# Query projection as one run of matmuls, score maxima interleaved with the output projection

## The edit

TensorE's body i computes the projection of the queries of chunk i+1 without score matmuls between its parts; only the small matmuls that spread the softmax sums stand in it. The 16 groups of score matmuls then alternate with the output projection of the first two token tiles of chunk i-1. VectorE normalises the attention output before the 16 maxima instead of among them. ScalarE and GpSimd have their orders changed to go with this. The 34 weight units are dealt out as 5, 6, 6, 6, 6, 5 instead of 6, 6, 6, 6, 5, 5. At the beginning the keys' factors are computed ahead of the queries', the first chunk of x comes in two halves, the gate and up weights are loaded later, the value product moves into body 0, and the maxima of the weights are spread over bodies 0 and 1.

```diff
-    UNITS_OF = (0, 6, 6, 6, 6, 5, 5, 0)
+    UNITS_OF = (0, 5, 6, 6, 6, 6, 5, 0)
...
@@ TensorE, body(i)
+                        if i >= 1:
+                            q_product(i + 1, 16, 36)
+                            spread_sums(i - 1, 0)
+                            spread_sums(i - 1, 1)
+                            q_product(i + 1, 36, 42)
+                            spread_sums(i - 1, 2)
+                            spread_sums(i - 1, 3)
+                            q_product(i + 1, 42, 48)
+                    else:
+                        for hg in range(HG):
+                            spread_sums(i - 1, hg)
                     pe.wait_ge(qs_dma[i % 2], STACK * (i // 2 + 1))
                     for n in range(TC * HG):
                         max_scores(i, n)
-                        if i < last:
+                        if i == 0:
                             q_product(i + 1, 16 + n * 2, 18 + n * 2)
-                        if i >= 1 and n in (8, 9, 11, 12):
-                            spread_sums(i - 1, (8, 9, 11, 12).index(n))
-                    if i >= 1:
-                        out_product(i - 1, 0, 1, 0, 2)
+                        elif n >= 4:
+                            t, kt = divmod(n - 4, KT)
+                            if t < 2:
+                                out_product(i - 1, t, t + 1, kt, kt + 1)
                     max_transposed(i)
                     if i >= 1:
-                        out_product(i - 1, 0, 1, 2, KT)
-                        out_product(i - 1, 1, 3)
+                        out_product(i - 1, 2, 3)
...
@@ VectorE, body(i)
                     if i >= 1:
                         sums(i - 1, 0)
+                        sums(i - 1, 1)
+                        for hg in range(HG):
+                            o_norm(i - 1, hg)
                     for n in range(TC * HG):
                         maximum(i, n)
-                        if i >= 1 and n == 1:
-                            sums(i - 1, 1)
-                        if i >= 1 and n in (9, 10, 12, 13):
-                            o_norm(i - 1, (9, 10, 12, 13).index(n))
+                        if i >= 1 and n in (11, 15):
+                            x_out(i - 1, (n - 11) // 4)
...
                     if i >= 1:
-                        x_out(i - 1, 0)
-                        for w in here[0:2]:
-                            unit_rounded(i, w)
-                        x_out(i - 1, 1)
-                        for w in here[2:3]:
+                        for w in here[0:4]:
                             unit_rounded(i, w)
                         x_out(i - 1, 2)
-                        for w in here[3:]:
+                        for w in here[4:]:
                             unit_rounded(i, w)
                         x_out(i - 1, 3)
...
@@ GpSimd, body(i): order of the low halves
-                    for w in (before[2:3] if i < last else before[0:3]):
+                    for w in (before[2:4] if i < last else before[0:3]):
                         unit_low(w)
                     if i >= 1:
                         rd_low(i - 1)
-                    for w in before[3:4]:
-                        unit_low(w)
                     if i < last:
                         q_low(i + 1, 1)
-                    for w in before[4:]:
-                        unit_low(w)
+                        for w in before[4:]:
+                            unit_low(w)
+                    else:
+                        for w in before[3:]:
+                            unit_low(w)
+                    if i < last:
+                        q_low(i + 1, 2)
                     if i >= 1:
                         o_low(i - 1, 0)
                         o_low(i - 1, 1)
                     if i < last:
-                        q_low(i + 1, 2)
+                        q_low(i + 1, 3)
                     if i >= 1:
                         o_low(i - 1, 2)
                         o_low(i - 1, 3)
-                    if i < last:
-                        q_low(i + 1, 3)
...
@@ SyncE, the beginning
-                sp.dma_start(xc[:], xchunk(x_rows, 0)).then_inc(x_in, 16)
+                sp.dma_start(xc[:, 0:TC // 2, :], xchunk(x_rows, 0)[:, 0:TC // 2, :]).then_inc(s["x_half"], 16)
+                sp.dma_start(xc[:, TC // 2:TC, :], xchunk(x_rows, 0)[:, TC // 2:TC, :]).then_inc(x_in, 16)
...
-                sp.wait_ge(s["xt_ps"], KT)
-                sp.dma_start(xc[:], xchunk(x_rows, S)).then_inc(x_in, 16)
...
                 stack_k(0, kh)
                 stack_k(1, kh)
+                sp.wait_ge(s["xt_ps"], KT)
+                sp.dma_start(xc[:], xchunk(x_rows, S)).then_inc(x_in, 16)
...
@@ VectorE, body(0) and body(1): maxima of the weights
                     if i == 0:
-                        up_maxima(5, FT)
-                        down_maxima()
+                        gate_maxima(5, FT)
+                        up_maxima(0, 5)
+                    if i in (1, 2):
+                        weight_powers(i - 1)
                     if i == 1:
-                        weight_powers()
                         unit_scales(i)
+                        down_maxima(0)
+                        down_maxima(1)
```

More of the change, by code:

```diff
@@ L287, in exchange @@
                     out_, in_ = units[i - 1] if i >= 1 else [], units[i]
+                    if i == 2:
+                        sp.wait_ge(s["wred_d"], KT)
                     for n in range(len(out_) + 2):
@@ L290, in exchange @@
                             cross_unit(out_[n])
+                            if not out_[n].down and n < len(in_):
+                                load_unit(in_[n])
                         if 1 <= n <= len(out_) and out_[n - 1].down:
                             store_unit(out_[n - 1])
-                        if 2 <= n < len(in_) + 2:
-                            if n - 2 < len(out_) and out_[n - 2].down:
-                                sp.wait_ge(w_st[n - 2], 16 * stores(out_[n - 2]))
+                        if 2 <= n < len(out_) + 2 and n - 2 < len(in_) and out_[n - 2].down:
+                            sp.wait_ge(w_st[n - 2], 16 * stores(out_[n - 2]))
                             load_unit(in_[n - 2])
@@ L405, in _ @@
                 link(c)
+                norm_stats(0)
+                pool.wait_ge(s["shift_ok"], 1)
                 pool.wait_ge(s["k_h"], 1)
@@ L500, in _ @@
                 q_low(0, 1)
+                q_low(0, 2)
                 norm_stats(1)
-                q_low(0, 2)
                 q_low(0, 3)
@@ L527, in _ @@
                 m.then_inc(s["ctx_ps"], 1)
[L528 to L533, removed]
                 def maxima_across(n, where, maxima):
@@ L545, in maxima_everywhere @@
                        ).then_inc(s["mx_b"], 1)
-                maxima_across(1, bank[0], mx[:, 0:5])
-                maxima_everywhere(1, bank[0], 5)
+                maxima_across(1, bank[1], mx[:, 2:5])
+                pe.wait_ge(s["ctx_t_ok"], 1)
+                for mt in range(KT):
+                    if mt == 2:
+                        maxima_everywhere(1, bank[1], 3)
+                    o = bank[6 + mt // 2][:, (mt % 2) * B * LKV:(mt % 2 + 1) * B * LKV]
+                    for c in range(CT):
+                        m = mm(o, wk_raw[:, c, mt * P:(mt + 1) * P], ctx_t[:, c, :], start=c == 0, stop=c == CT - 1)
+                m.then_inc(s["k_ps"], 1)
+                maxima_across(2, bank[0], mx[:, 0:2])
+                maxima_everywhere(2, bank[0], 2)
                 def transposes(i):
@@ L590, in max_scores @@
                     t, hg = divmod(n, HG)
-                    if i == 0 and n == 3:
-                        pe.wait_ge(s["mx_rd"], 2)
                     if n >= 4:
@@ L616, in spread_sums @@
                         if i == 0:
-                            pe.wait_ge(s["mx_rd"], 3)
+                            pe.wait_ge(s["mx_rd"], 4)
+                        if i == 1:
+                            pe.wait_ge(s["mx_rd"], 5)
                     if hg >= 2:
@@ L674, in attend, with v_product @@
                     m.then_inc(s["d_ps"], 1)
+                def v_product():
+                    pe.wait_ge(s["ld_v"], 16)
+                    pe.wait_ge(s["ld_s"], 16)
+                    pe.wait_ge(s["kf_ok"], 1)
+                    for b in range(B):
+                        for c in range(CT):
+                            mm(bank[6 + b][:], ctx_t[:, c, b * LKV:(b + 1) * LKV], wv_raw[:, c, :], start=c == 0, stop=False)
+                        m = mm(bank[6 + b][:], ones[0:1, :], bv_b[0:1, :], start=False, stop=True)
+                    m.then_inc(s["v_ps"], 1)
                 def body(i):
@@ L678, in body @@
                         transposes(i + 1)
-                        if i == 1:
-                            pe.wait_ge(s["of_ok"], HG)
-                            maxima_across(3, bank[6], w_max)
+                        if i == 0:
+                            pe.wait_ge(s["qf_ok"], KT)
```

(129 more changed lines are left out.)

18 lines of the change are left out of this document (5 added, 13 removed).

## What the kernel has to compute

```python
def reference(x, ctx_512, g_xattn, g_ffn, ...):      # x 2x2048x512, ctx 2x128x256
    q = layernorm(x) @ Wq + bq                       # 16 heads of 32
    k, v = ctx @ Wk + bk, ctx @ Wv + bv
    attn = softmax(q k^T / sqrt(32))
    x = x + tanh(g_xattn) * ((attn v) @ Wo + bo)
    def fp4_linear(a, w):                            # blocks of 16, 8 magnitudes
        return fp4(a) @ fp4(w).T
    n = layernorm(x)
    h = silu(fp4_linear(n, w_gate)) * fp4_linear(n, w_up)      # 1408 wide
    return x + tanh(g_ffn) * fp4_linear(h, w_down)
```

## Baseline

| | before |
|---|---|
| median of 3 runs | 1157.61 us (1154.51 to 1161.22) |
| profiled execution | 1163.51 us, span 1161.7 us |
| PE busy over the span | 1062.6 us (91%) |
| DVE / POOL / ACT busy | 940.7 / 574.7 / 452.0 us |
| 145 to 200 us: PE / DVE / POOL / ACT busy of 55 | 45.99 / 42.29 / 35.89 / 27.68 us, granted clock 0.91 |
| 400 to 450 us: PE busy of 50 | 35.24 us, granted clock 0.80 |
| 600 to 1160 us: PE busy of 560 | 553.60 us, granted clock 0.99 |

### Its profile

How to read it: one execution, slowest core, us unless ns; L and a number is a source line. 1 busy time by engine, 2 the same in 40 slices (tenths; PEclk the granted TensorE clock), 3 DMA queues, 4 the chain that set the end, 5 groups by cost and what they waited for, 6 DMA issues and landing times.

```text
span 1161.7 us, 16743 instructions
## 1 busy us (share of the span) xinstructions
PE 1062.6 (91%) x5546; PEld 498.1 (43%) x5546; DVE 940.7 (81%) x1976; ACT 452.0 (39%) x746; POOL 574.7 (49%) x571
## 2 busy tenths in 40 slices
PE   4879788878889878899999999999999999999997
PEld 3434243323334333444444444444444444444443
DVE  5689868676868674699998898998988989989963
ACT  2553545454656534233333333333333333333321
POOL 5335666757676544345435444444354354454442
PEclk8989989888999979999999999999999999999998
DMA  8845465645566673333334334323333333343241
GB/s 304 206 145 159 125 147 164 137 149 127 155 151 169 168 196 78 89 89 77 80 88 95 71 80 93 88 70 86 88 79 77 88 86 70 87 95 72 77 88 43
DMA packets 227653, 131.66 MB, mean 113 GB/s; under 512 B 178829, under 2 KB 193945, under 8 KB 227354
## 3 DMA queue, kind: packets, MB, share of 16 engines
q1 hardware_dynamic: 224032, 124.56, 42.7%
q10 hardware_dynamic: 3578, 6.56, 1.6%
HBM read 57.42 MB, written 19.66 MB: 66 GB/s over the span
## 4 chain that ended last, share of the span: by engine, by line
PE 68%; DVE 13%; POOL 5%; DMA 5%; issue 4%; ACT 2%; SPq 2%; ACTq 0%; POOLq 0%; DVEq 0%
PE bank L1513 39%; PE bank L1530 19%; PE bank L582 4%; DMA xc<-in_x_dram 2%; DVE xc L945 2%; POOL ohl L415 2%; DVE nm L958 1%; PE bank L601 1%; DVE w_unit L1022 1%; PE bank L668 1%; DVE xr L968 1%; PE bank L652 1%; DMA x_after_attention<-xr 1%; DMA xr<-in_x_dram 1%; POOL ql L411 1%
## 5 line engine op out<-in xcount | busy, mean ns | idle before, releaser
L1513 PE MATMUL bank<-gate_up,qf 128*128 128x512 f16 (+1 forms) x2304 | 464.9, 363 | 7.5 <-DVE xr L968 4.0
L1513 PEld LDWEIGHTS bank<-gate_up,qf 128*128 128x128 f16 x2304 | 226.1, 98 | 244.8 <-issue 8.0
L1530 PE MATMUL bank<-down_w,h_across 128*128 128x512 f16 x1056 | 235.9, 382 | 4.8 <-DMA h_across<-h_parts 4.8
L1463 POOL TENSOR_TENSOR h<-h,hsn 128x512 f32<-128x512 f32 (+1 forms) x96 | 93.4, 987 | 153.4 <-DVE hsn L1660 153.4
L1530 PEld LDWEIGHTS bank<-down_w,h_across 128*128 128x128 f16 x1056 | 103.9, 98 | 128.4 <-issue 8.9
L1578 ACT ACTIVATE bank<-h 128x512 f32<-128x512 f32 (+1 forms) x96 | 54.3, 566 | 236.2 <-DVE h L1634 236.2
L640 PE MATMUL bank<-woh,ohl 128*128 128x512 f16 x256 | 86.6, 404 | 25.4 <-POOL ohl L415 22.5
L1471 POOL TENSOR_TENSOR h_parts<-h,h_parts 128x512 f16<-128x512 f32 (+1 forms) x96 | 102.2, 1079 | 0.0
L1615 DVE TENSOR_TENSOR h<-sg,bank 128x512 f32<-128x512 f32 (+1 forms) x96 | 61.0, 636 | 46.0 <-ACT sg L1561 46.0
L1569 ACT CAST h_parts<-h 128x512 f16<-128x512 f32 (+1 forms) x96 | 55.9, 583 | 102.6 <-POOL h L1463 102.6
L1305 POOL TENSOR_TENSOR xc<-xc,xs 128x512 f32<-128x512 f32 x32 | 33.9, 1060 | 114.3 <-DVE xc L1300 114.3
(11 more groups left out here) (184 smaller groups left out, 1645.7 us busy)
## 6 DMA issues: line engine op xcount, KB each, us to landing
xc<-in_x_dram SPq DMA_DIRECT2D x8, 1024.0 KB, 7.1
qs<-qh SPq DMA_DIRECT2D x64, 128.0 KB
xr<-in_x_dram SPq DMA_DIRECT2D x8, 1024.0 KB, 5.3
x_after_attention<-xr SPq DMA_DIRECT2D x32, 256.0 KB, 2.9
xc<-x_after_attention SPq DMA_DIRECT2D x32, 256.0 KB, 2.9
yr<-x_after_attention SPq DMA_DIRECT2D x32, 256.0 KB, 3.0
out_dram<-yr SPq DMA_DIRECT2D x32, 256.0 KB, 2.0
qs<-ql SPq DMA_DIRECT2D x32, 128.0 KB
```

The source lines that it names most:

```text
L1463: g.tensor_tensor(blocks(hb[p][:, a:b]), blocks(hb[p][:, a:b]), per_block(hsn[:, a // BLK:b // BLK], WIDE[c] // BLK), ALU.mult).then_inc(s ...
L1513: m = mm(bank[GU_BANKS[c][half]][:, 0:WIDE[c]], xt[:, a, :], w[:, kt, col:col + WIDE[c]], start=n == 0, stop=n == 3 * KT - 1)
L1530: m = mm(bank[7][:], across(ft, h), w[:, ft, :], start=ft == 0 and n == 0, stop=ft == FT - 1 and n == 2)
```

## A guess before measuring

GpSimd's chain was taken to bound each attention body, then VectorE's maxima; about 15 us over six bodies plus 3 us for beginning and last body took 1157.6 to 1140 us, range 1120 to 1158.

## Measured

Run time went up by 4.9%.

The changed kernel takes 1215.84 us (median of 4 runs, 1213.97 to 1217.91) beside 1159.41 us for the kernel before on the same chip: the ratio is 1.0492, with a 95% interval of 1.0449 to 1.0536. It is slower by 4.9%, some 56 us. The profiled executions of the two, from which their traces are read, differ by 51.0 us (spans of 1212.7 and 1161.7 us).

A forecast was written before the change was run, and what follows sets the result against it.

The forecast's parts named there:

- beginning and last body: Start and last body of the attention part: about 3 us gained together, as maxima of weights are mostly moved.
- The step that GpSimd leaves the chain: Attention bodies: queries projected in one run give GpSimd earlier inputs; VectorE's maxima then bound the body at 24 to 25 us.
- The strongest other side: Spreading matmuls ahead of the maxima wait for GpSimd behind the residual, 4 us in seven bodies: 1168 us; slower, chance 0.13.
- The gain that was forecast: Six attention bodies with units: 2 to 3 us a body, about 15 us, maxima ending before GpSimd's 27.2 us.
- The feed-forward part: The part outside attention: claimed to be untouched by the change.
- the 22.5 us wait for the output's low halves: TensorE's wait in attention, about 3.2 us a body: taken as a sensible ceiling for the gain of about 15 us.

## Looking back

### Why the prediction was wrong

A body is one turn of the loop of the attention part, and times into a body count from its first low half of x.

**What was measured.** The change costs 56 us (1215.8 for 1159.4), and this has two main causes.

The first is the order inside the bodies. Put alone into the kernel before, it takes 1183 us for 1161, that is 22 us more. It loses through a ring: row maxima, their transfers and the stack of queries on one queue, store of x, load of the residual, GpSimd's residual additions, low half of the reciprocals, spreading matmuls, 16 maxima. Moving the four residual additions behind the low halves of the output takes 33 us off the changed kernel (1216 to 1183) and 32 us off the new body order alone (1183 to 1151). About 8 of the 33 us and 4 of the 32 come from elsewhere: VectorE's normalisation of x no longer runs beside these additions (1.9 us for 5.7 or 5.8, twice and once). With the additions moved, the new order is 0.8% faster than the kernel before.

The second is the beginning with the moved maxima of the weights. It is worth 31.5 us, the difference between the two kernels with the new body order and the moved residual, one with the new beginning and deal (1182.7) and one with the old (1151.2). With the residual at the head the same difference is 32.6 us (1215.8 and 1183.2).

**The step that failed first: beginning and last body, sized as a gain of 3 us together.** For the beginning the reasoning was that the maxima of weights are mostly moved and so cost the same elsewhere. But they move relative to a load that waits for them. The down weights may be loaded only when the gate maxima are done. In the changed kernel this load is issued just ahead of the row maxima of body 0, whose two 16 KB transfers then took 12.7 and 13.2 us to land, for 2.2 us elsewhere. Against the new body order with the old beginning, the changed kernel reaches body 1 24.6 us later. From row maxima to first exponential it takes 19.5 us for 4.2, which is 15.3 of them: 11 for the landing, and 4.3 because the load waits for the second gate maxima and holds up their issue. The row maxima come 4.4 later. The other 5.0 pass between the exponentials and body 1, where 3.3 us of up maxima now stand among attention's copies and the normalisation of x takes 5.7 us for 1.9, beside the residual additions.

Body 1 adds 5.4 us. The down maxima of 3.05, 1.61 and 1.54 us are now on its chain, and this share was read from the trace and not run by itself. Loading the down weights later was run: the kernel gained 9.6 us net, as it then stood in the way of the first residual and body 1 took 5.3 us more. By the Trainium skill, "DMA: Bandwidth & Descriptors", section "Queues, rings and completion order", each transfer engine takes the descriptors of a queue in ring order. By that rule, the trace agrees: two small transfers behind 3.8 MB on their queue took 13 us.

The last body was to gain a little and lost. From body 6 to the last row maxima the changed kernel takes 84.6 us for 65.1. Nearly all of these 19.5 us lie between the low half of the reciprocals and the row maxima: 21.3 for 10.4 us in body 6, and 20.9 for 12.7 in body 7. With the residual moved the stretch still takes 73.9 or 74.3 us.

**The step that GpSimd leaves the chain.** The prediction argued that with the queries projected in one run GpSimd would have its inputs early enough, and that VectorE's maxima would then bound the body at 24 to 25 us. This looked at the order of GpSimd's low halves, but not at what stands at the head of its queue. The residual additions need a load that may start only when the last store of x has landed, and in the changed kernel TensorE's wait for the low half of the reciprocals grew from 5.1 to 28.7 us in seven bodies. Even with the residual moved, GpSimd stays in the chain: the second pair of output low halves starts 17.2 us into body 2 (160.9 after 143.8), the output projection and its first addition follow, and the last step of the row maxima starts after 28.2 us.

**The strongest other side.** The prediction named this very wait, priced it at 4 us in each of seven bodies, and gave it little weight. Measured, it is 28.7 over 7, or 4.1 us a body, but that the mean came out is luck. The wait is 1.0 to 1.3 us in bodies 1 to 4, and 5.2, 5.6 and 13.4 us in bodies 5, 6 and 7. The kernel before had the ring in plain sight in its body 6:

```profile
353.00 5.03 DMA xr<-in_x_dram
358.10 4.88 POOL xr L424 x4
...
367.27 1.13 POOL rdl L419
```

The low half of the reciprocals came 4.3 us behind the late residual additions, and the row maxima followed 10.4 us later, since 6 of the 16 maxima had already begun. What the change does there could be read off: it puts all 16 maxima behind that point, and the last matmuls of the projection too. Measured, the same stretch is 21.3 us, 10.9 more: 6.6 from the first spreading matmul to the first maximum, and 12.2 for the maxima.

**The gain that was forecast.** It was to be 2 to 3 us a body, as the maxima would end 24 to 25 us into it, ahead of the 27.2 us at which GpSimd scaled the first unit. That step missed too. With the ring out of the way (the new order alone, with the residual additions moved) the maxima end 26.9 us into bodies 2 to 4, with one addition of the output among them and one right behind, and VectorE rounds the first unit at 28.9 us, where it did so at 29.1 in bodies 2 and 3 of the kernel before. The three bodies still take 148.1 us for 166.3, 6.1 less each, but from other places. Of the 18.2 us, 7.4 lie ahead of the first exponential: 1.5 in each of bodies 2 and 3, where two additions of the output no longer stand in the rounding, and 4.3 in body 4, which before began at a granted clock of 0.50 (253 to 259 us). That this comes to 2.5 us a body is luck.

The other 10.8 us lie behind the first exponential, and the old order with the residual moved has them as well (14.7, 14.8 and 14.3 us to the next body, where the kernel before takes 18.0, 18.9 and 17.6). 6.7 us of them are the normalisation of x, which took 4.77, 2.87 and 4.77 us beside GpSimd's residual additions and takes 1.91 without them. The whole gain is partly given back: body 1 is 3.3 us longer and the stretch from body 6 on 8.8 us longer, so 9.7 us are left by the last row maxima and 8.2 in the time.

**What was right.** The feed-forward part did not move (737 to 741 us from the last row maxima to the end in every kernel), and the 22.5 us wait for the output's low halves did nearly vanish (5.3 us). The deal of units hardly matters: with the old deal the changed kernel takes 1213.0 us for 1215.8, with overlapping intervals. What stays open is how the loss of the beginning outside the blocked transfers divides between its parts, as only the load was run alone. Open too is what part of the gain with the residual moved is the clock: the first 445 us have a granted clock of 0.93 there and 0.91 before.

### What to carry to other kernels

Before work is moved behind a wait, follow the wait's producer back through its own queue: an engine in order gives its result no earlier than the slowest input of everything ahead of it, and a store with a reload there makes a ring. When a reduction is moved, look for the loads that wait for it, and for small transfers that will then stand behind them on the same queue. Try the pieces of a large reordering one by one: here one move of four additions turned a loss of 22 us into a gain of 8.

### What the runs showed of the hardware

GpSimd's additions slow a VectorE instruction that has no input or output in common with them. VectorE's scaling and shift of x, 128x512 in f32, takes 0.54 us by the median, and four of them took 1.91 us in a row. Where they ran beside GpSimd's residual additions the four took 4.77 us in the kernel before, and 5.69 us in body 0 of the changed kernel:

```profile
105.27 5.69 DVE L968 TENSOR_SCALAR xc<-xc,small 128x512 f32<-128x512 f32 x4 [0.15 <-POOL small L393]
```

```profile
105.18 5.49 POOL L427 TENSOR_TENSOR xr<-xr,bo_b 128x512 f32<-128x512 f32 x4
```

Moving only the additions brings these four instructions of the changed kernel back to 1.92 us. By the Trainium skill, "SBUF — State Buffer", section "SBUF: two separate sides", VectorE in a two-port mode and GpSimd share one pair of ports, and whichever starts first has it for its whole instruction while the other waits. By that rule, the trace agrees: four of the one and four of the other start together and end within 0.3 us of each other, 5.5 to 5.7 us later.

One queue's issues are not free either: the transfers of the row maxima and the stack of the queries took 0.6 us each to issue, and the 15 of body 3 of the changed kernel 10 us together (263.9 to 273.9); the four stores of x were issued right behind them.
